# Router stage with the gate arithmetic deferred by one tile and all transposed slices evicted by ScalarE

**Profiler page.** One profiled execution on the slowest core, in us unless ns is written; L12 is line 12 of the kernel. 1 busy time (PEld: TensorE's weight loads), 2 busy tenths in 40 slices (PEclk: granted clock), 3 DMA queues, 4 the chain that ended last, 5 costly groups with the idle time before them and its releaser, 6 DMA issues.

```text
span 6407.9 us, 62637 instructions; the slowest of 8 cores (6387.8 to 6407.9 us)
## 1 busy us (share of the span) xinstructions
PE 5610.6 (88%) x23458; PEld 2246.1 (35%) x23458; DVE 1451.8 (23%) x2336; ACT 1561.6 (24%) x2259; POOL 150.5 (2%) x177
## 2 busy tenths in 40 slices
PE   2868677778888824999999999999999999999997
PEld 1322222232122212344344344344344344344342
DVE  3331221132111043121121121121121121121124
ACT  1024344403444512112112112112112112112111
POOL 0000000000000000000000000000000000000000
PEclk9978788888888856999999999999999999999998
DMA  4100001020001033213213213213213213213213
GB/s 93 20 26 1 27 14 27 20 43 17 0 14 27 1 99 63 30 27 50 30 27 50 30 27 50 30 27 50 30 27 50 30 27 50 30 27 50 30 14 112
DMA packets 195663, 223.51 MB, mean 35 GB/s; under 512 B 6238, under 2 KB 137758, under 8 KB 195370
## 3 DMA queue, kind: packets, MB, share of 16 engines
q0 software_dynamic: 175824, 151.02, 16.4%
q1 hardware_dynamic: 19546, 68.48, 3.2%
HBM read 345.33 MB, written 25.17 MB: 58 GB/s over the span
## 4 chain that ended last, share of the span: by engine, by line
PE 85%; DVE 7%; ACT 3%; issue 3%; DMA 2%; DVEq 0%; ACTq 0%; SPq 0%; POOL 0%; POOLq 0%
PE pw L959 28%; PE pw L990 14%; PE pbO L990 7%; PE pbE L990 7%; PE pbO L625 4%; PE pbE L615 4%; PE pbE L621 3%; PE pw L567 3%; PE pw L578 2%; PE pw L660 2%; PE pw L997 2%; PE pw L494 2%; PE pw L454 2%; PE pw L422 2%; PE pw L273 1%
## 5 line engine op out<-in xcount | busy, mean ns | idle before, releaser
L959 PE MATMUL pw<-T 128*128 128x512 bf16 x8192 | 1776.1, 379 | 0.1
L972 ACT ACTIVATE T<-pw,T 128x512 bf16<-128x512 f32 x1024 | 703.7, 687 | 3079.9 <-PE pw L959 3079.9
L959 PEld LDWEIGHTS pw<-T 128*128 128x128 bf16 x8192 | 801.0, 98 | 971.6 <-issue 9.6
L990 PE MATMUL pw<-T 128*128 128x512 bf16 x4096 | 937.5, 379 | 8.7 <-DVE T L1007 8.6
L594 ACT ACTIVATE T<-pw 128x1024 bf16<-128x1024 f32 x640 | 619.8, 1021 | 600.8 <-PE pw L567 303.5
L1007 DVE SCALAR_TENSOR_TENSOR T<-pbE,T 128x512 f32<-128x512 f32 x256 | 192.3, 751 | 2036.3 <-PE pbE L990 1507.0
L990 PEld LDWEIGHTS pw<-T 128*128 128x128 bf16 x4096 | 389.7, 98 | 560.5 <-issue 109.0
L1007 DVE SCALAR_TENSOR_TENSOR T<-pw,T 128x512 f32<-128x512 f32 x512 | 383.9, 751 | 631.8 <-PE pw L990 358.8
L990 PE MATMUL pbE<-T 128*128 128x512 bf16 x2048 | 491.0, 383 | 20.6 <-DVE T L1007 20.6
L990 PE MATMUL pbO<-T 128*128 128x512 bf16 x2048 | 486.7, 381 | 0.0
L273 PE MATMUL pw<-T 128*128 128x128 f32 x384 | 93.2, 424 | 397.1 <-DVE T L846 167.6
(11 more groups left out here) (107 smaller groups left out, 2442.5 us busy)
## 6 DMA issues: line engine op xcount, KB each, us to landing
T<-L_ffn_exp_W POOLq DMA_DIRECT2D x32, 2048.0 KB, 19.3
T<-L_ffn_exp_W POOLq DMA_DIRECT2D x128, 512.0 KB, 6.0
T<-xcore SPq DMA_DIRECT2D x32, 512.0 KB, 4.1
T<-x1s SPq DMA_DIRECT2D x32, 512.0 KB, 3.4
x1s<-T SPq DMA_DIRECT2D x16, 512.0 KB, 2.9
atts<-T SPq DMA_DIRECT2D x16, 512.0 KB, 2.6
T<-atts SPq DMA_DIRECT2D x16, 512.0 KB, 4.3
out<-T SPq DMA_DIRECT2D x16, 512.0 KB, 2.7
```

What stands on the lines that cost most here:

```text
L959: tk = kb.em("t", lambda E, sub=sub, ts_=ts_, kc=kc, slw=slw, bank=bank: E.matmul(out=pb[bank][:], lhsT=w1r[slw][:, kc * 256 + sub * 128:k ...
L972: tg = kb.em("s", lambda E, hc=hc, ts_=ts_, e=e, hq=hq, bank=bank: E.activation(out=gmv[:, hc * 2048 + ts_ * 512:hc * 2048 + ts_ * 512 + 512],
L990: tk = kb.em("t", lambda E, tt=tt, ds=ds, hc=hc, bank=bank, idx=idx, hq=hq: E.matmul(out=g4[bank], lhsT=gmv[:, hc * 2048 + tt * 128:hc * 2 ...
```

**Old kernel.**

| what | value |
|---|---|
| two runs | 6410.3 and 7016.02 us, median 6713.16 us |
| the profiled execution's own time | 6409.43 us |
| span of its slowest core (core 1) | 6407.9 us |
| spans of the 8 cores | 6387.8 to 6407.9 us |
| busy: TensorE, VectorE, ScalarE | 5610.6, 1451.8, 1561.6 us |
| 260 to 2270 us, both attentions | TensorE 1598.93 us busy, granted clock 0.84 |
| 2270 to 2506 us, router | TensorE 36.94, VectorE 123.54, ScalarE 43.23 us busy, granted clock 0.51 |
| 2506 to 2800 us, first expert work | TensorE 293.58 us busy, granted clock 0.99 |
| 2800 to 6407 us, experts | TensorE 3554.62 us busy, granted clock 1.00 |

**Computes.**

```python
def _layernorm(x, eps=1e-5):                     # over the last axis, no weights
    m = mean(x); v = var(x)
    return (x - m) / sqrt(v + eps)

x = x + _layernorm(attn(_layernorm(x)))          # first attention, causal, 16 heads
h = _layernorm(x)                                # input of the FFN block
# FFN block, B = 8, T = 2048, D = 1024, E = 8 experts, top 2
h = h + attention(layernorm(h, ln1_g, ln1_b))    # second attention
flat = layernorm(h, ln2_g, ln2_b)
logits = flat @ gate_W + gate_b                  # 8 logits a token
top_v, top_i = top_k(logits, 2)
w = softmax(top_v)                               # scattered into w_full[token, expert]
for e in range(8):
    mid = gelu(flat @ exp_W1[e] + exp_b1[e])     # 1024 -> 4096
    out = out + w_full[:, e:e+1] * (mid @ exp_W2[e] + exp_b2[e])
x = x + _layernorm(h + out)
```

**Modification.**

`transpose8` takes the evicting engine of each bank as an argument. `epi1` and the router stage now name ScalarE for both banks; the first norm stage keeps VectorE for bank 0. In the router stage the gate arithmetic of a tile becomes a function that is emitted one tile later, after the staging of the next tile and ahead of its transposes and evictions; the last tile's is emitted behind the loop. TensorE's gate product waits for the last eviction of each bank and the staging instead of for all that VectorE and ScalarE had been given.

```diff
-        def transpose8(src1024, src_tok, evac, src_res=None):
+        def transpose8(src1024, src_tok, evac, src_res=None, engines=("v", "s")):
...
-                eng = "v" if bank == 0 else "s"
+                eng = engines[bank]
...
-            transpose8(scrY, t1, evac_h1, src_res=r_scrY)
+            transpose8(scrY, t1, evac_h1, src_res=r_scrY, engines=("s", "s"))
...
+        pend_gm = [None]
         for tt in range(NT):
...
-            transpose8(t2stage, t2tok, evac_h2, src_res=r_t2s)
+            if pend_gm[0] is not None:
+                pend_gm[0]()
+                pend_gm[0] = None
+            ev_toks = []
+            transpose8(t2stage, t2tok, lambda c, pap, eng: ev_toks.append(evac_h2(c, pap, eng)) or ev_toks[-1],
+                       src_res=r_t2s, engines=("s", "s"))
             bank = tt % 2
             kb.reuse("t", gres[bank])
-            kb.wt("t", ("v", kb.cnt["v"]))
-            kb.wt("t", ("s", kb.cnt["s"]))
+            for et in ev_toks[3:4] + ev_toks[7:8]:
+                kb.wt("t", et)
+            kb.wt("t", t2tok)
...
+            def gmath(tt=tt, bank=bank, tk=tk):
+                nonlocal gate_prev_s
+                kb.wt("v", tk)
+                kb.wt("v", gate_prev_s)
...
+            pend_gm[0] = gmath
+        if pend_gm[0] is not None:
+            pend_gm[0]()
+            pend_gm[0] = None
         kb.produce(r_h2, [("v", kb.cnt["v"]), ("s", kb.cnt["s"])])
```

More of the change, by code:

```diff
@@ L875, in build_nc @@
             kb.produce(gres[bank], tk)
[L876 to L905, removed]
+            def gmath(tt=tt, bank=bank, tk=tk):
+                nonlocal gate_prev_s
+                kb.wt("v", tk)
+                kb.wt("v", gate_prev_s)
+                kb.em("v", lambda E, bank=bank: E.tensor_tensor(
+                    out=gsc[:, 0:8], in0=gbank[bank][:, 0:8], in1=gbb, op=OP.add))
+                tg = kb.em("v", lambda E: E.reduce_max(out=gsc[:, 8:9], in_=gsc[:, 0:8], axis=AX.X), inc=1)
+                kb.used(gres[bank], tg)
+                kb.em("v", lambda E: E.tensor_scalar(
+                    out=gsc[:, 9:17], in0=gsc[:, 0:8], scalar1=gsc[:, 8:9], scalar2=None, op0=OP.is_equal))
+                kb.em("v", lambda E: E.scalar_tensor_tensor(
+                    out=gsc[:, 17:25], in0=gsc[:, 9:17], scalar=-1.0e30, in1=gsc[:, 0:8],
+                    op0=OP.mult, op1=OP.add))
+                kb.em("v", lambda E: E.reduce_max(out=gsc[:, 25:26], in_=gsc[:, 17:25], axis=AX.X))
+                tg = kb.em("v", lambda E: E.tensor_tensor(
+                    out=gsc[:, 26:27], in0=gsc[:, 25:26], in1=gsc[:, 8:9], op=OP.subtract), inc=1)
+                kb.wt("s", tg)
+                kb.em("s", lambda E: E.activation(out=gsc[:, 27:28], in_=gsc[:, 26:27], func=AF.Exp))
+                kb.em("s", lambda E: E.activation(out=gsc[:, 28:29], in_=gsc[:, 27:28], func=AF.Ln, bias=CONSTS[:, 1:2]))
+                tw1 = kb.em("s", lambda E: E.activation(out=gsc[:, 29:30], in_=gsc[:, 28:29], func=AF.Exp, scale=-1.0), inc=1)
+                gate_prev_s = tw1
+                kb.wt("v", tw1)
+                kb.em("v", lambda E: E.tensor_scalar(
+                    out=gsc[:, 30:31], in0=gsc[:, 29:30], scalar1=-1.0, scalar2=1.0,
+                    op0=OP.mult, op1=OP.add))
+                kb.em("v", lambda E: E.tensor_scalar(
+                    out=gsc[:, 32:40], in0=gsc[:, 17:25], scalar1=gsc[:, 25:26], scalar2=None, op0=OP.is_equal))
+                kb.em("v", lambda E: E.tensor_scalar(
+                    out=gsc[:, 40:48], in0=gsc[:, 32:40], scalar1=gsc[:, 30:31], scalar2=None, op0=OP.mult))
+                kb.em("v", lambda E, tt=tt: E.scalar_tensor_tensor(
+                    out=wfull[:, tt * 8:(tt + 1) * 8], in0=gsc[:, 9:17], scalar=gsc[:, 29:30],
+                    in1=gsc[:, 40:48], op0=OP.mult, op1=OP.add), inc=1)
```

**After the run.** New time over old: 0.9883, so faster.

| | kernel before | kernel after |
|---|---|---|
| executions compared | 6410.3, 6411.83, 6413.71, 6414.93, 6474.02 us | 6348.65, 6349.19, 6348.58, 6350.46, 6351.03 us |
| median of all executions | 6634.21 us (10) | 6578.18 us (12) |
| first residual sum of the router to first expert matmul | 230.3 us (core 5) | 165.6 us (core 5) |

The ratio after to before is 0.9883, with a 95% interval of 0.9839 to 0.9926; the 6474.02 of before is in it, and over the other four the ratio of the means is 6349.6 / 6412.7 = 0.9902. The medians of the table are higher because more than half of the executions of either kernel, 6474 to 7272 us before and 6551 to 7199 us after, had a lower granted clock on one die or both, and all of these but 6474.02 are left out of the comparison.

What follows compares the result with a forecast made beforehand. The prediction took the router stage as bound by one serial chain, with VectorE setting the period after the change. Savings of 65.5 - 2.2 - 1 = 62 us from the profiled 6409 gave 6347 us, range 6320 to 6390.

Steps and rivals of the forecast that it cites:

- the starting term of the sum: Whole kernel: the profiled 6409 us of the kernel before, from which the 62 us saving was subtracted to give 6347 us.
- The period: Router stage: VectorE sets the time per tile, 5.78 + 0.1 + 4.06 = 9.94 us, instead of 14.31 us.
- 4.36 us that VectorE was said to stand: Router tile: VectorE stands 4.36 us between staging and gate arithmetic; the previous tile's 4.06 us of arithmetic goes there.
- ScalarE's eight evictions: Router tile: 3.0 us, from about 2.7 to 5.8 us after staging; gate product ends near 6.4, ahead of 9.9.
- The count of tiles: Router stage, sixteen tiles: 15 intervals each shortened from 14.31 to 9.94 us, 65.5 us saved.
- The last tile: End of router stage: nothing to hide behind, arithmetic starts some 2.2 us later, 6.4 + 0.1 instead of 4.36.
- The epilogue of the first attention: Second eviction moves to ScalarE: 1.5 us more there, 1.4 less on VectorE, neither on the path; 1 us lost at last tile.
- The other side: All 32 tiles: ScalarE's longer eviction ends last and the arithmetic hides nothing; 32 x 1.5 = 48 us added, 6457 us.

**Why the prediction's saving was right and its starting time was not.**

**The main cause.** The gain is the deferral of the gate arithmetic. Before, each of the 16 router tiles went through staging, transposes, evictions, gate product and 4.06 us of gate arithmetic in one chain, and VectorE stood idle for much of it; the period from tile to tile was 14.20 us. With the arithmetic moved behind the next tile's staging, and nothing else changed but TensorE's wait, the period was 11.30 us and the kernel took 6368.0 us, 45 of the 63 us gained. VectorE now sets the period, so taking four evictions (1.36 us) from it is worth 1.23 us a tile: with them on ScalarE too the period is 10.07 us and the kernel takes 6349 us. TensorE's narrower wait has no part in it: with the old wait put back the kernel took 6347.7 us.

**The step that failed is the starting term of the sum.** The prediction took its 62 us from "the profiled 6409" and set the range 6320 to 6390 us around the result. That term is the time of a single execution. The ten executions of the kernel before run from 6410.3 to 7272.2 us with a median of 6634.2, and the two known ahead had been 6410.3 and 7016.02 us; the twelve of the kernel after run from 6348.6 to 7199.2 us with a median of 6578.2, 188 us above the upper bound. So the starting term was 225 us under the median, and the range allowed nothing for the executions with a lower granted clock, a possibility that the prediction does not mention. The medians are 56 us apart. The forecast of 6347 us does hold where the clock is 0.93: 6348.6 to 6351.0 us, 63 us less than before. Why some executions get the lower clock no run here settles.

**The period.** The prediction added up VectorE's work in a tile, norm, sum and staging 5.78, a gap of 0.1 and the arithmetic 4.06, to 9.94 us; 10.07 us were measured. The missing 0.13 us is the staging's wait for ScalarE's norm factor, 1.05 us where it had been 0.91. Of the 4.36 us that VectorE was said to stand before, it had worked 1.37 on its own four evictions (the timeline of a tile shows it idle for 1.34 and 1.65); that is the work which ScalarE has now.

**ScalarE's eight evictions stay off the path.** They were expected from 2.7 to 5.8 us after the staging and the gate product at 6.4. Measured from the staging's end (2395.77) they ran from 2.6 to 5.5 us, and the product ended at 6.0; its arithmetic starts at 10.2.

**The count of tiles was off, and two errors nearly cancel.** The saving between the tiles was put at 15 x (14.31 - 9.94) = 65.5 us. But the interval between the first two tiles has no arithmetic in it and took 6.3 us, 3.6 less than counted, while the other 14 took 10.13 us on average, 0.19 more each and 2.7 in all; 66.6 us were saved. The 14.31 is a mean that holds five longer periods, the 9.94 a sum without any.

**The last tile** was to lose 2.2 us and lost 1.8: its arithmetic began 6.98 us after the start of its staging instead of 5.18.

**The epilogue of the first attention** was said to be off the path, with 1 us lost at its last tile. The evictions moved there alone gave a ratio of 1.0001 (0.9987 to 1.0015), and from the first staging of the epilogue to the last were 886.0 to 891.5 us on the eight cores before and 887.7 to 889.4 with them moved, so no loss was seen; one of 1 us could not have been. What the prediction missed is that TensorE's transposes start 0.4 us later in most tiles there, with which the last section deals.

**The other side** was that ScalarE's longer eviction ends last and costs 48 us. With that eviction in the router but without the deferral it does end last: the period rose by 0.54 us, not by the 1.5 us that this rival counted, since it may begin when the first bank is transposed, ahead of the second. With the deferral nothing waits for it but the gate product, whose arithmetic is asked for 4 us later.

**Beside the Trainium skill.** The Trainium skill's page "TensorEngine Tiling (Array Packing)", section "PSUM Bottleneck", advises to use both ScalarE and VectorE for the evacuation of PSUM, for the case that tiling has sped up TensorE and the copy may have become the bottleneck. By that rule the split eviction should be the better one here too. The trace agrees while neither engine set the period, 14.20 us a tile split against 14.74 on ScalarE alone, and differs once VectorE sets it, 11.30 us split against 10.07 on ScalarE alone; there the measurement decides.

**What to carry to other kernels.**

When an engine stands in a chain between two pieces of its own work, putting the independent piece of the previous iteration into that wait shortens the period by what it covers; count the period as the work of the engine that is then full, and count first and last iteration by themselves. Whether moving work off an engine pays depends on whether it is full at that place: taking the same four evictions from VectorE gained 1.23 us a tile after the deferral, cost 0.54 us before it, and changed nothing measurable in the attention's epilogue. So cost the parts of such a change together and in order, not one by one: the deferral alone gave 44.3 us of stage time (230.2 to 185.9, up to the first weight load of the experts) and the evictions alone took 8.4 (230.2 to 238.6), yet together they gave 64.6 (230.2 to 165.6). And a forecast of a time, other than one of a saving, stands on its starting term: one profiled execution of 6409 us says nothing of a median of 6634.

**What the runs showed of the hardware that was not expected.**

Waits that were long satisfied may cost time where they stand in front of an instruction that others wait for. In the first attention's epilogue VectorE and ScalarE took one bank each before; with both on ScalarE the first transpose of a tile has up to four more waits, for ScalarE's four earlier evictions, which had been over for more than 10 us. The timeline of the kernel before, core 1:

```profile
956.39 0.81 DVE L706 TENSOR_SCALAR T<-T 128x1024 f32<-128x1024 f32 x1
...
957.35 1.94 PE L273 MATMUL pw<-T 128*128 128x128 f32 x8 [10.12 <-DVE T L706]
...
959.08 5.23 PE L660 MATMUL pw<-T 128*128 128x512 bf16 x16
```

And of the kernel with only the epilogue's evictions moved, core 1:

```profile
955.66 0.81 DVE L706 TENSOR_SCALAR T<-T 128x1024 f32<-128x1024 f32 x1
...
957.04 1.94 PE L273 MATMUL pw<-T 128*128 128x128 f32 x8 [10.55 <-DVE T L706]
...
958.78 4.94 PE L660 MATMUL pw<-T 128*128 128x512 bf16 x16
```

The transposes start 0.57 us after VectorE's end instead of 0.15, 0.42 us more beside up to four more waits. The 16 projection matmuls behind them took 0.29 us less, 4.94 instead of 5.23, which gave most of it back; why was not settled. In the router the staging gained a third wait, for TensorE, and its gap grew from 0.91 to 1.05 us, though only to 0.98 with the deferral alone, which has the same waits there. No run changed the number of waits by itself, so that the waits are the cause is argued and not shown. The Trainium skill's page "VectorE: DVE Perf Modes", section "The DRAIN you can't avoid", tells of eight copies that took the same 13.88 us with a semaphore after each as with one after the last; those semaphores stood between copies of one engine, and no run here repeats that.
